# Graph attention, then self-attention: spreading the k column by DMA instead of by TensorE transposes

## What was changed

From group 4 on the k columns of a group are written by one transfer from `fp` into a buffer of 4 x 128 numbers in device memory, and read back by a second one into all 128 partitions of a new SBUF tile `k_rows`. Both are issued by SyncE, between its loads and stores. VectorE reads k from that tile and waits for the second transfer. TensorE's transposes of these groups are gone, and the bank is no longer taken by them; groups 0 to 3 are as before.

```diff
 BANK_USES = [
-    [("kb", 2), ("Q1", 4), ("fp0", 1), ("fp1", 1), ("fp3", 1), ("AG0", 2), ("K1", 3)],
+    [("Q1", 4), ("fp0", 1), ("fp1", 1), ("fp3", 1), ("AG0", 2), ("K1", 3)],
...
+WHERE["kb"] = (0, None, None)
+SPREAD_FROM = 4
...
+        k_rows = sb("k_rows", G, N)
...
+        k_kept, k_spread = sem("k_kept"), sem("k_spread")
...
-                if 0 <= t - other_lag < T and not (other == "kb" and t - other_lag < 2):
+                if 0 <= t - other_lag < T:
...
+            def keep_k(u):
+
+                for g in range(G):
+                    sp.wait_ge(drained[f"fp{g}"], u.n + 1)
+                at_least(sp, k_spread, 16 * (u.n - SPREAD_FROM))
+                sp.dma_start(k_kept_rows.rearrange("g p -> p g"), fp[u.parity][:, :, D + 1],
+                             allow_slow_non_contiguous=True).then_inc(k_kept, 16)
+
+            def spread_k(u):
+
+                sp.wait_ge(k_kept, 16 * (u.n - SPREAD_FROM + 1))
+                sp.wait_ge(drained["kb"], u.n)
+                sp.dma_start(k_rows[:, :, :], k_kept_rows.partition_broadcast(P)).then_inc(k_spread, 16)
...
                 store(Group(0), 0)
...
+                if lives(t - 1, 2):
+                    keep_k(Group(t - 1))
                 if lives(t - 6):
                     store(Group(t - 6), 1)
                 if lives(t - 3, 1):
                     load_adjT(Group(t - 3))
+                if lives(t - 1, 2):
+                    spread_k(Group(t - 1))
                 if lives(t - 5):
                     store(Group(t - 5), 0)
...
             def iteration(t):
-                if lives(t - 2, 2):
-                    broadcast_k(Group(t - 2))
                 if lives(t - 6):
                     project_out(Group(t - 6), 1)
...
             def make_logits(u):
 
-                bank = k_bank(u)
-                dve.wait_ge(filled["kb"], u.n + 1)
+                if u.n < SPREAD_FROM:
+                    k_of = k_bank(u)[:, :].rearrange("p (g n) -> p g n", g=G)
+                    dve.wait_ge(filled["kb"], u.n + 1)
+                else:
+                    k_of = k_rows
+                    dve.wait_ge(k_spread, 16 * (u.n - SPREAD_FROM + 1))
                 v.tensor_scalar(q_eff[:, :], fp[u.parity][:, :, D], logit_bias[:, 0:1], None, ALU.add).then_inc(q_eff_ready, 1)
                 dve.wait_ge(mask_ready, u.n + 1)
                 dve.wait_ge(q_eff_ready, u.n + 1)
                 for g in range(G):
-                    last = v.scalar_tensor_tensor(logit[:, g, :], bank[:, g * N:(g + 1) * N],
+                    last = v.scalar_tensor_tensor(logit[:, g, :], k_of[:, g, :],
                                                   q_eff[:, g:g + 1], mask[:, g, :], ALU.add, ALU.add)
                 has_drained(last, "kb")
```

More of the change, by code:

```diff
@@ L68, in exists, with gat_then_attention @@
         return 0 <= self.n < T
-def gat_then_attention(nc, xT, adj, adjT, fc_w, fc_wT, vectors, qk_b, wT, row_vectors, out):
+def gat_then_attention(nc, xT, adj, adjT, fc_w, fc_wT, vectors, qk_b, wT, row_vectors, k_kept_rows, out):
     with ExitStack() as ctx:
@@ L284, in enter @@
                 load_adj(Group(5))
+                keep_k(Group(4))
+                spread_k(Group(4))
                 store(Group(0), 0)
@@ L1530 @@
     out = nc.dram_tensor("out", (B, N, D), F32, kind="ExternalOutput").ap()
-    gat_then_attention(nc, *args, out)
+    k_kept_rows = nc.dram_tensor("k_kept_rows", (G, N), F32, kind="Internal").ap()
+    gat_then_attention(nc, *args, k_kept_rows, out)
     r = run_bass_kernel_spmd(nc, [arrays], core_ids=[0])
```

## The computation

```python
feat_proj = jnp.einsum('bnh,oh->bno', feats, fc_w) + fc_b
q = jnp.einsum('bnh,oh->bno', feat_proj, q_w) + q_b
k = jnp.einsum('bnh,oh->bno', feat_proj, k_w) + k_b
logits = q + jnp.swapaxes(k, 2, 1)
masked = logits + (1.0 - adj_mat) * NEG_INF
masked = jnp.where(masked >= 0, masked, LEAKY_SLOPE * masked)
atten = jax.nn.softmax(masked, axis=-1)
out = jnp.einsum('bnm,bmh->bnh', atten, feat_proj)
```

## The kernel as it stood

| | |
|---|---|
| median of three runs | 914.54 us (912.05 to 916.03) |
| the profiled execution, its own time | 914.47 us |
| its span in the profile | 912.7 us |
| granted TensorE clock | 0.997 |
| PE (TensorE matmul) busy | 886.3 us, 97% |
| DVE (VectorE) busy | 694.8 us, 76% |
| ACT (ScalarE) busy | 610.1 us, 67% |
| POOL (GpSimd) busy | 686.4 us, 75% |
| DMA, share of 16 engines | 18.7% |
| packets under 512 B | 2928 of 33410 |
| median from issue to landing, 512 KB load of x | 3.6 us |
| the same, 256 KB load of adjT | 3.3 us |
| the same, 256 KB store | 2.2 us |

### Its profile

One profiled execution on the slowest core, in us unless ns is written; L12 is line 12 of the kernel. 1 busy time (PEld: TensorE's weight loads), 2 busy tenths in 40 slices (PEclk: granted clock), 3 DMA queues, 4 the chain that ended last, 5 costly groups with the idle time before them and its releaser, 6 DMA issues.

```text
span 912.7 us, 33331 instructions
## 1 busy us (share of the span) xinstructions
PE 886.3 (97%) x14246; PEld 798.3 (87%) x14246; DVE 694.8 (76%) x1397; ACT 610.1 (67%) x1321; POOL 686.4 (75%) x546
## 2 busy tenths in 40 slices
PE   8899999999999999999999999999999999999975
PEld 8788999989999998999998899999899999987864
DVE  4568777877877886877787787788787778776666
ACT  4565777666677676677766667776666776765543
POOL 2366877787877778787777888777879777776764
PEclk9999999999999999999999999999999999999999
DMA  5102212121221121122212122222212211111011
GB/s 196 47 25 71 71 60 61 59 66 42 71 72 60 58 62 49 59 72 67 64 49 71 48 60 71 60 60 60 58 50 71 71 60 50 36 37 36 25 37 35
DMA packets 33410, 54.31 MB, mean 60 GB/s; under 512 B 2928, under 2 KB 20848, under 8 KB 33264
## 3 DMA queue, kind: packets, MB, share of 16 engines
q1 hardware_dynamic: 33264, 52.19, 18.7%
HBM read 35.40 MB, written 16.78 MB: 57 GB/s over the span
## 4 chain that ended last, share of the span: by engine, by line
PE 93%; DVE 4%; ACT 1%; POOL 1%; issue 1%; DVEq 0%; POOLq 0%; ACTq 0%
PE f_ps L336 40%; PE a_ps L503 9%; PE s_ps L429 7%; PE o_ps L476 7%; PE s_ps L448 6%; PE f_ps L388 6%; PE a_ps L479 6%; PE s_ps L442 3%; PE a_ps L496 3%; PE f_ps L378 1%; PE f_ps L371 1%; DVE neg_max L1054 1%; PE s_ps L351 1%; PE s_ps L435 1%; POOL probs L1366 1%
## 5 line engine op out<-in xcount | busy, mean ns | idle before, releaser
L1366 POOL TENSOR_TENSOR probs<-probs,adj_clip 128x512 f32<-128x512 f32 x252 | 335.6, 1348 | 98.5 <-ACT probs L753 98.2
L1054 DVE TENSOR_REDUCE neg_max<-s_ps 128x4 f32<-128x512 f32 x256 | 163.6, 679 | 3.2 <-PE s_ps L429 3.2
L1047 DVE SCALAR_TENSOR_TENSOR x1T<-f_ps,cols,xT_in 128x512 f32<-128x512 f32 x64 | 48.1, 751 | 149.3 <-PE f_ps L388 149.0
L753 ACT ACTIVATE probs<-s_ps 128x512 f32<-128x512 f32 x256 | 132.6, 603 | 30.6 <-PE s_ps L448 27.6
L476 PE MATMUL o_ps<-probs,V 128*32 128x128 f32 x2048 | 105.1, 277 | 0.4 <-POOL probs L1366 0.3
L1378 POOL TENSOR_TENSOR out_gamma<-scaled,rows 128x512 f32<-128x512 f32 x63 | 84.3, 1339 | 27.5 <-DVE scaled L1120 27.5
L479 PE MATMUL a_ps<-probs,ones 128*32 128x128 f32 x2048 | 103.6, 274 | 0.0
L1081 DVE TENSOR_TENSOR OT_lo<-OT,OT_hi 128x512 fp32r<-128x512 f32 x64 | 88.4, 1382 | 1.6 <-ACT OT_hi L732 1.6
L1358 POOL TENSOR_TENSOR x1T_lo<-x1T,x1T_hi 128x512 fp32r<-128x512 f32 x62 | 78.2, 1285 | 12.6 <-ACT x1T_hi L721 12.6
L1352 POOL TENSOR_TENSOR atten<-exp,rinv 128x512 f32<-128x512 f32 x32 | 33.4, 1042 | 69.7 <-DVE rinv L1040 69.7
L1387 POOL TENSOR_TENSOR out_sb<-out_gamma,rows 128x512 f32<-128x512 f32 x63 | 82.6, 1312 | 0.2
(11 more groups left out here) (131 smaller groups left out, 2644.3 us busy)
## 6 DMA issues: line engine op xcount, KB each, us to landing
xT_in<-in_xT SPq DMA_DIRECT2D x32, 512.0 KB, 3.6
out<-out_sb SPq DMA_DIRECT2D x63, 256.0 KB, 2.2
adj_in<-in_adj SPq DMA_DIRECT2D x32, 256.0 KB, 2.9
adjT_in<-in_adjT SPq DMA_DIRECT2D x32, 256.0 KB, 3.3
w_in<-in_wT SPq DMA_DIRECT2D x1, 1024.0 KB, 7.5
fcw_nat<-in_fc_w SPq DMA_DIRECT2D x1, 256.0 KB, 2.8
fcw_in<-in_fc_wT SPq DMA_DIRECT2D x1, 256.0 KB, 5.0
rows<-in_row_vectors SPq DMA_DIRECT2D x1, 256.0 KB, 8.2
```

Of the source, the lines that this page charges most:

```text
L753: fn(probs[p][:, r, :, :, :], s_ps[r][:, :], ACT.Exp).then_inc(exp_ready, 1)
L1054: v.tensor_reduce(neg_max[:, r, :], s_ps[r][:, :].rearrange("p (j n) -> p j n", j=S * C), AX_X, ALU.max, negate=True).then_inc(max_ready, 1)
L1366: g_.tensor_tensor(probs[p][:, r, :, :, :], probs[p][:, r, :, :, :], adj_clip[:, S * p:S * (p + 1), :].unsqueeze(2).to_broadcast([P, S, C, ...
```

## On the chip

The edit cost 26.3% of the run time.

The changed kernel takes 1155.01 us (median of four, 1148.77 to 1157.8) against 915.28 us before (median of four; the three of the table and one more): 1.263 times as long, 95% interval 1.260 to 1.266. The profiled execution took 1148.77 us, with a span of 1147.0 us.

A forecast was written before the change was run, and what follows sets the result against it. The tensor engine was taken to bound the kernel, busy 97% of the span. A VectorE delay of 1.5 us in 28 slots, 42 us, passed on to it, gave 956 us, 8 times in 10 between 922 and 973.

The forecast's parts named there:

- the one on the transfers: From the last projection's copy to q_eff, about 10 us: two transfers of some 3 us each should be in time.
- The transposes: TensorE in steady-state slots: dropping four saves 0.44 us, naively 12.3 us over 28 groups, but mostly lengthens the shiftsT wait.
- VectorE's wait for GpSimd: Between q_eff and shiftsT: logits with both inputs in SBUF wait for GpSimd, 1.0 to 1.8 us in 28 slots.

## Afterwards

### Why the prediction was wrong

The forecast was 956 us (922 to 973), slower; measured were 1155 us. The direction was right, by luck: the main cause was not seen.

**The main cause.** The first transfer writes the k columns to device memory as 512 pieces of 4 bytes that lie next to one another in 2 KB. With this write alone added to the kernel before, and nobody reading the result, the kernel took 1129.1 instead of 912.9 us: 216 of the 240 us. The same 512 pieces written 64 bytes apart cost nothing (912.56 against 912.72 us), and into SBUF next to nothing (914.75 against 912.91 us). The packed write takes 10.1 to 11.8 us up to its landing, against 2.1 us with the distance. While it is under way, other traffic with device memory crawls, TensorE works only in drops, and VectorE and ScalarE have long idle times (11.57 and 4.85 us in one slot).

**The step that failed** is the one on the transfers: "Two transfers of some 3 us each, like those of the page, should be in time; if not, it adds to the loss." It took the write's time from transfers of 256 to 512 KB in long rows, and asked only whether k would be late. Neither was right. The write takes 11.0 us in the median, and its price is hardly lateness: the only long wait for k is one of 10.9 us, in group 4, which costs TensorE 9.9 us. From group 5 on k comes in time, but only because the slots have become longer: in one slot the logits' q_eff starts 17.5 us after the write's issue, where the forecast reckoned with about 10. The price is what the write does to everything else. No row given of the kernel before had a write of pieces of 4 bytes into device memory, so the step rested on nothing, and the range should have said so.

**Why TensorE stands still** isn't shown. In the kernel after, a stop begins 3.4 to 5.2 us behind the issue of the write in 27 of the 28 groups, and the profile gives no releaser for it ("issue"). A guess is that its instructions come late. The page of the kernel before has 113 packets of a queue q8 called instruction, 1.85 MB: 16 KB each, one for 252 of TensorE's 28,492 matmuls and weight loads. The Trainium skill, "Advanced Engine Details and Errata", section ISA Cache, gives the size of a cache line for instructions as 16 KB, 256 instructions; the 252 per packet agree with it, if these packets are all TensorE's. The page counts them on the same 16 DMA engines. In the kernel after, such a packet starts at 539.4 us, where a stop begins (539.65), and it takes 45.0% of 16 engines in 1 us, 7.2 us:

```profile
q8 instruction: 1, 0.02, 45.0%
```

But that is the longest of all. In the trace of the kernel after, 10 of the 112 such packets take over 2 us; none of the 113 of the kernel before does (the longest takes 1.7 us). In the other 17 stops the next one starts 11 us or more behind the write's issue, when the stop is over or nearly so. With the write alone added to the kernel before, the packet seen in one stop took only 1 us (6.0% of 16 engines in 1 us); the stop began at 562.02 us, and the packet came between 563 and 564. So it is shown that the packed write makes the engines stop. That late instruction loads are the link is a guess that these packets neither bear out nor exclude, as the profile doesn't show when a packet was asked for.

**Of the loss, part is clock.** Of the 234.3 us by which the spans differ, 146.3 us are idle time of TensorE (135.8 us of it in the stops) and 88.0 us are more busy time, though it does 12.3 us less work: 28 groups x 0.44 us of transposes. So about 100 us are matmuls at the lower clock in and after the stops, where 0.50 is granted. The forecast had no term for that.

**The transposes.** They were to save 12.3 us of TensorE's time and to bring next to nothing, since VectorE's chain ends last there. That wasn't tested by itself: in every run without them the logits came from SBUF. Whether removing them would pay with another way to spread k stays open.

**VectorE's wait for GpSimd, the forecast's main term.** It forecast that logits with k and mask both in SBUF wait for GpSimd's operations, 1.0 to 1.8 us a group (by its own rows the lower value is 1.1). The mechanism exists. With the packed write made only once, and the second transfer repeated, the kernel took 990.55 us and four logits took 3.09 us in a slot, 1.96 us more than before. With both transfers made only once it took 992.46 us, and one logit operation 888 ns in the mean instead of 345. So the two kernels are 78 to 80 us slower, where the forecast said 28 to 50. The waits had the forecast size: TensorE waited 64.4 us for shiftsT, against 4.2 us before. Without the one wait described below, of 9.1 us, that is 51 us more, 1.8 us a group, the upper end of the forecast. Two things came on top. The matmuls after each wait run at a lower clock: of the 78.8 us by which the span of the 990.55 us kernel is longer, 19.3 us are more busy time of TensorE, about 31.6 us when the missing transposes are taken into account (905.6 against 886.3 - 12.3). And the first k came late once, in group 4, which cost 9.1 us. In the changed kernel itself the mechanism isn't seen: the logits take 346 ns each, as GpSimd has run out of work during the stop. So the forecast came to the right side by a term that doesn't act in the kernel it was made for. The two prices don't add either: 216 and 78 would make 294, and 240 was measured.

The Trainium skill, "SBUF — State Buffer", section Who interferes with whom, says that a VectorE instruction with two SBUF inputs contends with a GpSimd instruction that reads SBUF, and that one with at most one such input doesn't, outside the two-port modes. The 888 and 345 ns agree.

**What stays open.** Why 512 packed pieces need 10 to 12 us up to their landing, and in which unit they wait; whether the 64 bytes that neighbours share matter or the 2 KB that they all fill; by what way TensorE is held up; and why the stops are longer in the changed kernel (135.8 us of "issue") than with the write alone added to the kernel before (111.6 us).

### What to carry to other kernels

Don't write single numbers side by side into device memory, as a strided column to a packed buffer does. Look for the smallest piece of a transfer and for how near the pieces lie, not for its bytes: 2 KB cost a core 7.7 us each time, and 64 bytes of distance removed that. A kernel that keeps TensorE busy throughout pays twice for each stop, once in idle time and once in clock. And before an operand moves from PSUM to SBUF, look at what GpSimd does at that moment: with a second SBUF source the operation has to wait for it, here with 2.6 times the duration (888 against 345 ns).

### What the runs showed of the hardware

- 512 pieces of 4 bytes to device memory, packed into 2 KB: 10.1 to 11.8 us up to the landing, and +216 us in 28 transfers, 7.7 us each. 64 bytes apart: 2.1 us and no cost. 512 bytes apart: 2.0 us and 0.4%, in one execution. Into SBUF: 2.0 us and 0.2%.
- The Trainium skill, "DMA: Bandwidth & Descriptors", section Specifications, gives 512 B as the least transfer for full rate, below which the DMA engine does a read-modify-write. Here the small size alone cost the kernel nothing, as pieces of 4 bytes at 64 bytes of distance show (912.56 against 912.72 us). Whether such a read-modify-write is what takes the time with packed neighbours no run shows.
- During the packed write a load in long rows crawled: between 541 and 543 us, 36 packets, 34 of them of 2 KB, took 50.2% of 16 engines, 0.45 us each in the mean. In the kernel before the median of the 2 KB packets is 0.08 us. Of the 17920 packets of 1 KB (the stores and part of the weights), 148 took over 3 us in the kernel after and none before.
- Of the write issued at 535.92 us the DMA engines' last packet was over at 538.3 us; the landing came at 546.0.
- Wait and clock: behind a wait of TensorE of 1.98 us the stretch from 513 to 518 us was granted 0.66. In the stop that began at 539.65 us, with only drops of work in it, 1.00 was granted up to 542 us, 0.86 from 542 to 544, and 0.50 from 544 to 552.
